# Grouped attention with softmax and a feed-forward block: groups of heads taken in pairs, with row tiles for the scores and column tiles for the sums of values

## The edit

Two groups are taken together. Keys and queries are transposed in fp32, two groups in one transpose, and only then cut into a rounded part and a rest, by ScalarE and VectorE as they come out of PSUM. Group one lies on partitions 0 to 63 and group two on 64 to 127, and each score is three products over 64 rows (rounded by rounded, rounded by rest, rest by rounded), issued for the two groups in turn. One buffer of three PSUM banks holds the scores of both groups. The probabilities leave PSUM whole, in fp32, 768 columns in one instruction: ScalarE takes the first group's and VectorE the second's. The sums over the keys are plain fp32 products with the 64 values of a group, the two groups on the two column halves of the array. The two-part values, their cutting on GpSimd, the swap by DMA and the product that adds the halves are gone; a transpose takes the last one's place. GpSimd normalizes a whole batch of x at once. The loops are unrolled. The diff, cut to its core:

```diff
-        k_split = [sb(f"k_split{i}", [TT, NT, 2, DH], F32R) for i in range(2)]
-        values = [sb(f"values{i}", [TT, NT, 2 * DH], F32R) for i in range(2)]
-        q_split = sb("q_split", [P, NJ, 2 * DH], F32R)
-        qt = [sb(f"qt{i}", [P, QW], F32R) for i in range(2)]
-        kt = [sb(f"kt{i}", [P, 2, T], F32R) for i in range(2)]
...
+        kt_hi = [sb(f"kt_hi{i}", [P, T], F32R) for i in range(2)]
+        kt_lo = [sb(f"kt_lo{i}", [P, T], F32R) for i in range(2)]
+        qt_hi = [sb(f"qt_hi{i}", [P, QW], F32R) for i in range(2)]
+        qt_lo = [sb(f"qt_lo{i}", [P, QW], F32R) for i in range(2)]
...
-        pt_hi = [sb(f"pt_hi{c}", [TT, CH[c], NT, P], F32R) for c in range(2)]
-        pt_lo = [sb(f"pt_lo{c}", [TT, CH[c], NT, P], F32R) for c in range(2)]
...
+        probs_t = [[sb(f"probs_t{c}{gg}", [TT, CH[c], NT, P]) for gg in range(2)] for c in range(2)]
...
-        s_ps = [ps(f"s_ps{i}", 1024) for i in range(2)]
-        pt_ps = [ps(f"pt_ps{i}", 512) for i in range(2)]
...
+        s_ps = ps("s_ps", 1536)
+        pt_ps = ps("pt_ps", 1536)
         o_ps = ps("o_ps", 512)
         m_ps = ps("m_ps", 512)
...
+        SA = {0: ((0, 512, 0), (512, T, 512)), 1: ((0, 238, 786), (238, T, 1024))}
+        SR = ((0, T), (786, 1536))
...
-            def swap_keys(g_no, slot):
-
-                sp.wait_ge(prep_act, g_no * 4 + 2)
-                for half in range(2):
-                    sp.dma_start(kt[slot][DH * half:DH * (half + 1), 1, :].bitcast(F32),
-                                 kt[slot][DH * (1 - half):DH * (2 - half), 0, :].bitcast(F32)).then_inc(swapped, 16)
-
...
-            def put_values(g_no, slot):
-                pool.wait_ge(k_cut, g_no * 2 + 2)
-                await_(pool, weighed, g_no * 2 - 2)
-                pool.sem_inc(pool_passed, 1)
-                src = k_split[slot][:, :, :, :].rearrange("p t s d -> p t (s d)").bitcast(F32)
-                pool.tensor_tensor(values[slot][:, :, :], src,
-                                   ones[0:TT, :].unsqueeze(2).to_broadcast([TT, NT, 2 * DH]),
-                                   ALU.mult).then_inc(v_put, 1)
-
...
+            def layer_norm(b):
+                par = b % 2
+                pool.wait_ge(ln_v, LN * b + LN)
+                pool.tensor_tensor(ln_rstd[:, par, :], ln_var[:, :], power[:, 0:NJ], ALU.pow).then_inc(ln_pow, 1)
+                pool.wait_ge(ln_pow, b + 1)
+                if b >= 2:
+                    pool.wait_ge(kq_filled, 4 * NPAIR * (b - 1))
+                for j in range(NJ):
+                    pool.tensor_scalar(xn[:, par, j, :], x_raw[:, par, j].rearrange("p g d -> p (g d)"),
+                                       ln_mean[:, par, j:j + 1], ln_rstd[:, par, j:j + 1],
+                                       ALU.subtract, ALU.mult).then_inc(ln_out, 1)
+
+            def add_x(v, c):
+                b, n = v // NPAIR, v % NPAIR
+                pool.wait_ge(normed, 2 * v + c + 1)
+                pool.tensor_tensor(x1_pair[:, tiles(c)], x1_pair[:, tiles(c)],
+                                   x_raw[:, b % 2, tiles(c), 2 * n:2 * n + 2, :], ALU.add).then_inc(added, 1)
+
...
+            def turn_att(v, c):
+                pe.wait_ge(att_out, 2 * v + c + 1)
+                for i in range(CH[c]):
+                    j = C0[c] + i
+                    last = pe.transpose(m_ps[:, i * P:(i + 1) * P], att_t[:, j * P:(j + 1) * P], ident[:, :])
+                last.then_inc(at_filled, 1)
+
...
+            def scores(u, j):
+                s, slot = u * NJ + j, u % 2
                 if j == 0:
-                    pe.wait_ge(prep_act, g_no * 4 + 3)
-                    pe.wait_ge(swapped, g_no * 32 + 32)
+                    pe.wait_ge(kq_out, 4 * u + 3)
                 if j == CH[0]:
-                    pe.wait_ge(prep_act, g_no * 4 + 4)
-                await_(pe, masked, n - 1)
-                q = qt[slot][:, j * P:(j + 1) * P]
-                for c0, c1 in ((0, 512), (512, T)):
-                    pe.matmul(s_ps[buf][:, c0:c1], q, kt[slot][:, 0, c0:c1], start=True, stop=False)
-                    last = pe.matmul(s_ps[buf][:, c0:c1], q, kt[slot][:, 1, c0:c1], start=False, stop=True)
-                last.then_inc(scored, 1)
-
+                    pe.wait_ge(kq_out, 4 * u + 4)
+                if s:
+                    pe.wait_ge(masked[0], s)
+                    pe.wait_ge(masked[1], s)
+                for k in (1, 0):
+                    for i in range(3):
+                        q_of, k_of = ((qt_hi, kt_hi), (qt_hi, kt_lo), (qt_lo, kt_hi))[i]
+                        for gg in range(2):
+                            k0, k1, at = SA[gg][k]
+                            d = slice(DH * gg, DH * (gg + 1))
+                            if gg == 1 and k == 0 and i == 0:
+                                pe.wait_ge(shared_bank, s + 1)
+                            last = pe.matmul(s_ps[:, at:at + k1 - k0], q_of[slot][d, j * P:(j + 1) * P],
+                                             k_of[slot][d, k0:k1], start=(i == 0), stop=(i == 2))
+                            if i == 2 and k == 0:
+                                last.then_inc(scored[gg], 1)
+                            elif i == 2 and gg == 0:
+                                last.then_inc(shared_bank, 1)
+
+            def turn_probs(s, gg, part_of):
+                if part_of == 0:
+                    pe.wait_ge(expd[gg], s + 1)
+                    if s:
+                        pe.wait_ge(pt_out[1], s)
+                if gg == 1 and part_of == 1:
+                    pe.wait_ge(pt_out[0], s + 1)
+                order = ((0, 1, 2, 3), (4, 5)) if gg == 0 else ((2, 3, 4, 5), (0, 1))
+                for t in order[part_of]:
+                    last = pe.transpose(pt_ps[0:TT, (gg * NT + t) * P:(gg * NT + t + 1) * P],
+                                        probs[gg][:, t * TT:(t + 1) * TT], ident[:, :])
+                if part_of == 1:
+                    last.then_inc(turned[gg], 1)
+
+            def weigh(v, c, t0):
+                b, n = v // NPAIR, v % NPAIR
+                if t0 == 0:
+                    pe.wait_ge(pt_out[0], v * NJ + C0[c] + CH[c])
+                    pe.wait_ge(pt_out[1], v * NJ + C0[c] + CH[c])
+                    if v or c:
+                        pe.wait_ge(att_out, 2 * v + c)
+                for t in (t0, t0 + 1):
+                    for gg in range(2):
+                        g = 2 * n + gg
+                        last = pe.matmul(o_ps[DH * gg:DH * (gg + 1), 0:CH[c] * P],
+                                         ctx_sb[:, b % 2, t, g * DH:(g + 1) * DH], probs_t[c][gg][:, :, t, :],
+                                         start=(t == 0), stop=(t == NT - 1))
+                if t0 == NT - 2:
+                    last.then_inc(weighed, 1)
+
...
-                for t in (2 * third, 2 * third + 1):
-                    for k, src in enumerate((pt_hi[c], pt_lo[c])):
-                        last = pe.matmul(o_ps[:, 0:width], values[slot][:, t, :], src[:, :, t, :],
-                                         start=(t == 0 and k == 0), stop=(t == NT - 1 and k == 1))
...
-            all_periods(pe, period)
-            sum_partitions(1, B * NJ)
+                    s = u * NJ + j - 1
+                    if here:
+                        scores(u, j)
+                    if nxt:
+                        lot_mid(u, j)
+                    if 0 <= s < PAIRS * NJ:
+                        turn_probs(s, 0, 0)
+                        turn_probs(s, 0, 1)
+                        turn_probs(s, 1, 0)
+                    lot_end(u, j)
+                    if 0 <= s < PAIRS * NJ:
+                        turn_probs(s, 1, 1)
+                    if here and j >= 5:
+                        weigh(u, 0, 2 * (j - 5))
+                    if before and j == 0:
+                        weigh(u - 1, 0, 4)
+                    if before and 1 <= j <= 3:
+                        weigh(u - 1, 1, 2 * (j - 1))
+            pe.wait_ge(xt_out, 2 * PAIRS)
+            for step in range(2):
...
+            def keys_queries_hi(v, lot):
+                slot = v % 2
+                act.wait_ge(kq_filled, 4 * v + lot + 1)
+                dst, at, cols = lot_at(slot, lot, kt_hi, qt_hi)
+                act.activation(dst[:, at:at + cols], m_ps[:, 0:cols], ACT.Copy).then_inc(kq_hi, 1)
...
+            def probs_out(s):
+                v, j = s // NJ, s % NJ
+                c = chunk_of(j)
+                act.wait_ge(turned[0], s + 1)
+                if v:
+                    act.wait_ge(weighed, 2 * v - 1 + c)
+                act.activation(probs_t[c][0][:, j - C0[c], :, :], pt_ps[0:TT, 0:NT * P], ACT.Copy).then_inc(pt_out[0], 1)
+
+            def exponentials(s, gg):
+                slot, j = (s // NJ) % 2, s % NJ
+                act.wait_ge(masked[gg], s + 1)
+                if s:
+                    act.wait_ge(turned[gg], s)
```

(233 more changed lines are left out.)

482 lines of the change are left out of this document (130 added, 352 removed).

## The computation

```python
# x (16,224,2048), ctx (16,750,512), mask (224,750); up (16,128,512), down (16,512,128)
def attention(q, k, v, mask):              # k is v is ctx
    xq = q.reshape(b, s, 8, 4, 64)
    xk = k.reshape(b, t, 8, 64)
    xv = v.reshape(b, t, 8, 64)
    scores = jnp.einsum('bsgrd,btgd->bgrst', xq, xk) / 8.0 + mask
    probs = softmax(scores, axis=-1)
    return jnp.einsum('bgrst,btgd->bsgrd', probs, xv).reshape(b, s, 2048)

x = x + jnp.tanh(g_xattn[0]) * attention(layernorm(x), ctx, ctx, mask)
x = x + jnp.tanh(g_ffn[0]) * ffn(layernorm(x), up, down, perm)   # 16 heads: gelu(t @ up) @ down
```

## Where the time went without the edit

| | before |
|---|---|
| time, median of 3 runs | 3464.06 us |
| span of the profiled execution | 3465.0 us |
| TensorE matmuls (PE), busy | 3102.1 us, 90% |
| VectorE (DVE), busy | 2777.4 us, 80% |
| ScalarE (ACT), busy | 2478.2 us, 72% |
| GpSimd (POOL), busy | 1651.7 us, 48% |
| probabilities out, rounded part (ACT, 125x384) | 1792 times, 495 ns each |
| exponential (ACT, 128x750) | 896 times, 929 ns each |

### Profiler output for the unedited kernel

How to read it: one execution, slowest core, us unless ns; L and a number is a source line. 1 busy time by engine, 2 the same in 40 slices (tenths; PEclk the granted TensorE clock), 3 DMA queues, 4 the chain that set the end, 5 groups by cost and what they waited for, 6 DMA issues and landing times. The chain is left out here.

```text
span 3465.0 us, 71531 instructions
## 1 busy us (share of the span) xinstructions
PE 3102.1 (90%) x19644; PEld 2839.8 (82%) x19644; DVE 2777.4 (80%) x5493; ACT 2478.2 (72%) x4959; POOL 1651.7 (48%) x1463
## 2 busy tenths in 40 slices
PE   1999999999999999999999999999588888888744
PEld 1999898988989898898989889899567777777644
DVE  1888888888888888888888888888579999999711
ACT  0888888888888888888888788888455655656511
POOL 2444444444444454444444444444276677666400
PEclk9999999999999999999999999999889999999966
DMA  6131313123131322313132131311232222212199
GB/s 114 32 73 34 67 33 73 50 55 73 33 72 34 72 52 50 75 28 72 38 67 62 43 72 33 73 33 33 61 100 89 78 94 97 97 73 88 64 328 350
DMA packets 266444, 265.23 MB, mean 77 GB/s; under 512 B 127808, under 2 KB 228160, under 8 KB 258592
## 3 DMA queue, kind: packets, MB, share of 16 engines
q1 hardware_dynamic: 257760, 176.63, 23.2%
q0 software_dynamic: 4608, 58.72, 4.3%
q10 hardware_dynamic: 4032, 29.36, 2.1%
HBM read 127.41 MB, written 88.11 MB: 62 GB/s over the span
## 5 line engine op out<-in xcount | busy, mean ns | idle before, releaser
L703 DVE CUSTOM_DVE_ANT_0 neg_scores<-s_ps,mask_sb 128x750 f32<-128x750 f32 x896 | 839.7, 937 | 297.2 <-PE s_ps L455 233.3
L716 DVE TENSOR_TENSOR pt_lo<-pt_ps,pt_hi 125x384 fp32r<-125x384 f32 x1792 | 917.0, 550 | 66.6 <-ACT pt_hi L597 55.5
L597 ACT ACTIVATE pt_hi<-pt_ps 125x384 fp32r<-125x384 f32 x1792 | 798.4, 495 | 194.5 <-PE pt_ps L466 183.4
L587 ACT ACTIVATE probs<-neg_scores,neg_max 128x750 f32<-128x750 f32 x896 | 832.0, 929 | 41.1 <-DVE neg_max L703 35.5
L466 PE MATMUL pt_ps<-ident,probs 128*125 128x128 f32 x5376 | 798.1, 283 | 6.8 <-DVE pt_lo L716 1.4
L466 PEld LDWEIGHTS pt_ps<-ident,probs 128*125 128x125 f32 x5376 | 680.7, 190 | 13.8 <-issue 13.2
L454 PE MATMUL s_ps<-kt,qt 128*128 128x512 f32 (+1 forms) x1792 | 614.7, 343 | 74.6 <-DMA kt<-kt 74.6
L482 PE MATMUL o_ps<-pt_hi,values 125*128 125x512 f32 (+1 forms) x1536 | 633.9, 413 | 0.8 <-ACT att_t L611 0.8
L482 PE MATMUL o_ps<-pt_lo,values 125*128 125x512 f32 (+1 forms) x1536 | 564.8, 368 | 0.0
L455 PE MATMUL s_ps<-kt,qt 128*128 128x512 f32 (+1 forms) x1792 | 558.2, 337 | 0.0
L370 POOL TENSOR_TENSOR values<-k_split,ones 125x768 fp32r<-125x768 f32 x128 | 187.8, 1467 | 753.7 <-PE o_ps L482 725.0
(11 more groups left out here) (88 smaller groups left out, 5247.5 us busy)
## 6 DMA issues: line engine op xcount, KB each, us to landing
kt<-kt SPq DMA_DIRECT2D x256, 187.5 KB, 2.9
x_raw<-in_x_dram SPq DMA_DIRECT2D x64, 448.0 KB, 10.2
x1t_scratch<-x1t_sb SPq DMA_DIRECT2D x128, 224.0 KB, 3.1
z_in<-zt_scratch SPq DMA_DIRECT2D x28, 1024.0 KB, 16.9
out_dram<-z_out ACTq DMA_DIRECT2D x28, 1024.0 KB, 7.9
ctx_sb<-in_ctx_dram SPq DMA_DIRECT2D x16, 1500.0 KB
w_raw<-in_L_ffn_up_dram SPq DMA_DIRECT2D x16, 256.0 KB, 2.7
w_raw<-in_L_ffn_down_dram SPq DMA_DIRECT2D x16, 256.0 KB, 3.1
```

Of the source, the lines that this page charges most:

```text
L587: act.activation(probs[s % 2][:, :], neg_scores[s % 2][:, :], ACT.Exp, bias=neg_max[:, s:s + 1], scale=-1.0, accum_out=row_sum[:, s // NJ, ...
L597: act.activation(pt_hi[c][:, j - c * CH[0], half * HALF:(half + 1) * HALF, :], pt_ps[half][0:TT, 0:HALF * P], ACT.Copy).then_inc(hi_out[ha ...
L703: dve.tensor_tensor_reduce(out=neg_scores[s % 2][:, :], in0=s_ps[s % 2][:, 0:T], in1=mask_sb[:, s % NJ, :], scale=-1.0, scalar=3.0e38, op0 ...
L716: dve.tensor_tensor(pt_lo[c][at], pt_ps[half][0:TT, 0:HALF * P].rearrange("p (t c) -> p t c", c=P), pt_hi[c][at].bitcast(F32), ALU.subtrac ...
```

## Measured

Run time went up by 1.7%.

The changed kernel took 3522.36 us, the median of four runs (3519.32 to 3523.63), against 3463.41 us for the kernel before, the median of four runs too. The ratio is 1.017 (95% interval 1.016 to 1.018): 59 us slower. All but 3 us of it arises in attention. The product with which TensorE closes attention first starts at 2482.8 us in the profile before and at 2539.1 us in the one after, 56 us later; what follows is the same code.

A forecast was written before the change was run, and what follows sets the result against it. TensorE was taken to bound attention: 28 us of work plus 4 to 5 for changes of kind, with waits 35 us a pair against 37.6. 64 pairs save 170 us, giving 3290 us, range 3110 to 3580.

The forecast's parts named there:

- TensorE sets the pace: Attention: TensorE bounds it, busy in 976 of 1000 us, with a pair of groups taking 37.6 us before the change.
- near 30 us a pair: VectorE and ScalarE in attention after the change: VectorE near 29 us a pair of groups, both engines near 30.
- both kinds of halves overlap: Row halves in scores give 9 us per pair against 9.5; column halves in sums give 8.2 against 9.7.
- The strongest way to slower: Column halves don't overlap, or fp32 sums cost more: 8 us more a pair gives 3800 us, half of that about 3540.
- the count of 35 us a pair: Attention after the change: counted TensorE work plus waits for one score buffer and shared banks, 35 us per pair of groups.
- 28 us and 4 to 5 for changes of kind: TensorE's work per pair: 28 us for scores, sums and all transposes, plus 4 to 5 for changes between kinds of product.
- Sums: The 24 plain fp32 sums per pair: 8.2 us with overlapping column halves, 16.3 without, against 9.7 before.
- the 0.39 of four transposes: Plain fp32 sums: 512 columns at the transposes' rate are 0.39 us, and two passes make 0.78.
- the rate of 0.097 us: TensorE's transposes: 0.097 us each by distances of starts, 0.58 us for six.
- Scores: Twelve short products for two tiles' scores: about 1.2 to 1.4 us if row halves overlap, 9 us per pair against 9.5.
- the single score buffer: Attention: with one score buffer the next scores wait for both masks; part of the 35 us a pair, not priced apart.
- the shared banks of the small transposes: Attention: small transposes share banks, a wait included in the 35 us a pair and not priced apart.

## Looking back

### Why the prediction was wrong

The prediction was 3290 us, in a range of 3110 to 3580, with faster as the likeliest outcome. The measured 3522 us lie inside the range and on the other side of 3463.

- That TensorE sets the pace was right. With half of the sums over the keys left out, the period of a pair of groups (14 tiles) fell by 4.1 us for 4.6 us less of TensorE's time; with the sums made 5.8 us longer it rose by 5.7. VectorE and ScalarE were counted near 30 us a pair and measured 27.2 and 21.6; the figure for ScalarE had no sum behind it. As both wait for TensorE, that changed nothing.
- That both kinds of halves overlap was right. For the column halves of the sums: with 8 of the 24 products moved to the other group's half the kernel took 3905 us for 3522. For the row halves of the scores: twelve products whose lengths one after another are 2.04 us (six of 0.23 and six of 0.11) take 1.46 us. The strongest way to slower that the prediction named, halves that don't overlap, is not what happened.
- The step that failed is the count of 35 us a pair, which the trace has at 38.9. About half of the gap is work priced too low: 28 us and 4 to 5 for changes of kind were counted, and 34.7 are spent even in the kernel whose two largest waits were loosened (3327 us, below). Sums: 9.9 us for 8.2, since a plain fp32 pass over 512 columns is 0.43 us and not the 0.39 of four transposes, and the rest of it is changes of kind. Transposes: the rate of 0.097 us came from the distance between the first of six and the next product, divided by six; but that product starts 0.03 us after the last transpose and the one behind it is late. From start to start they are 0.109 us, and 111 of them make 1.3 us more. Scores: 10.3 us for 9, about half of it from changes of the tiling.
- The other half is waits, and these made the kernel slower than before. The prediction had waits only as what was left over between the counted work and 35 us, 2 to 3 us, and put them on the single score buffer and on the shared banks of the small transposes. Measured are 4.3 us: 1.0 us that went from TensorE's counted work when the two waits were loosened (35.65 to 34.66), and 3.3 us of idle time (0.9 before). None of the idle time is for the score buffer. The prediction had the place of 1.9 us of it right: they come before the small transposes, for VectorE, which empties their one bank behind its copies and statistics. The other 1.4 us it had left out: they come before the last two transposes of the probabilities, which need ScalarE's release of a bank shared by both groups.

The main cause of the measured outcome: TensorE's work for a pair of groups hardly fell, from 36.8 to 35.7 us, while its idle time rose from 0.9 to 3.3 us. The product that added the halves is gone (3.0 us), but the plain fp32 sums on two column halves take 9.9 us where the two-part sums took 10.0, the scores take 0.4 us more and the turning of the probabilities 1.5 (11.6 for 10.1), if each transpose before is counted with its own 0.109 us. 1.3 us more for each of 64 pairs is 84 us, and from the first transpose of probabilities to the last the kernel after does take 84 us more. It lost only 59, because that first transpose came 28 us earlier: before, TensorE waited 33 us for the first swap of the keys by DMA. That the waits decide the sign is shown: with the columns in the shared bank copied out first and the bank released after them, the kernel took 3409 us, with VectorE emptying the bank of the small transposes earlier in its order 3430, and with both 3327, 195 us less than the changed kernel and 136 us less than the one before.

In the table by kind of product the turning of probabilities grew by 2.5 us a pair (9.1 to 11.6), and the starts in the trace tell of what. 0.95 us is only the shift: before, the last transpose of a slot was charged 28 ns, 12 times a pair. 0.6 us is the change to column-tiled sums, 6 times a pair at 203 ns for 109. 0.7 us is the time to the modelled end of a transpose (273 ns for 109) where TensorE then stands idle, 4 times a pair, and most of the rest is transposes that start 0.21 us and not 0.11 behind one another. With the two waits loosened 0.4 us of the 2.5 went.

### What to carry to other kernels

When a change makes every engine less busy and the time goes up, look at the engine that sets the pace and list who released it: here four short waits, the longest of each 0.5 to 1.7 us, and each from a bank of PSUM with two owners or from the order on an engine that was itself idle for three tenths of the time. Before a change that puts several uses on one bank, write down for each use which instruction empties it and what stands before that instruction in its engine's queue. Price a kind of product by the distance of starts within a run of them, not by the distance to the next kind divided by their number (0.097 us for 0.109 here), and price the change between kinds apart.

### What the runs showed of the hardware

- Plain fp32 products with 64 output columns, on the two column halves, run at the same time: four products (eight records) of 512 columns take 1.87 us, so a pass over 512 columns (one record; a product has two) takes 0.43 us for two halves at once. The four take 2.72 us when three of them are on one half.
- The order of the two halves' products within a slot of four made no difference (3524.6 and 3522.4 us): with both products of one half first, the records still started in couples, 14 ns apart for 7 in turn. A record doesn't name its half; that a couple is one record of each follows from the 2.72 us above. The Trainium skill (TensorE: Matmul & The Clock Gate, Part 3: Packing small matmuls) says that matmuls start strictly in program order. These traces don't agree: in blocks, the second half's first record stands behind four of the first half in the kernel's order and starts 14 ns after the first of them.
- A change between full, row-tiled and column-tiled products showed about 0.1 us: from column-tiled sums to row-tiled scores 523 ns for about 427, from these to full transposes 320 for about 230, and from full transposes to column-tiled sums 203 for 109. In the kernel before, with untiled products, the change from sums to scores cost nothing (227 ns for 233). The sums were also plain fp32 only after, and no run separates that from the tiling.
- Row-tiled products of unequal length overlap: three each of 512 and 238 columns on each of two row halves take 1.46 us, for 2.04 us one after another.
- GpSimd's normalizing of 128x512 with two per-row scalars took 2081 ns, against 938 ns for each of its two single operations on 128x448 before. TensorE waited for neither in the middle stretch.
